# First stage of a two-level patch and window attention by quarters of x, with the first head's weights loaded ahead of part of the others

### What is the reference?

```python
fl = _ln(xf, pn_g, pn_b)                       # patches, 1024 features each
pw = _attn(fl, Wqk_p, PDH)                     # 8 heads of 128
pv = _heads(fl @ Wv_p)
pf = pw @ pv + _dwconv(pv, conv_p_w, conv_p_b)
pf = _merge(pf) @ Wout_p
ww = _attn(_ln(pl, pln_g, pln_b), Wqk_w, WDH)  # pl: x pooled by 4 by 4, one token a window
wv = _heads(_ln(xw, wn_g, wn_b) @ Wv_w)        # a window as one token of 16384 features
wf = nds @ wv + _dwconv(wv, conv_w_w, conv_w_b)     # nds: ww off its diagonal, scaled
wfeat = diag_scaled @ pfh + _merge(wf) @ Wout_w     # diag_scaled: its diagonal; pfh: pf by heads
y = wfeat + x                                  # back in image order
out = conv2(relu(conv1(y))) + y
```

### Which lines change?

x arrives in four quarters, on top of the issue list, and the convolutions' taps are loaded by ScalarE's queue. The sums over 8 columns are made by pairwise additions of each quarter (`sum2`, `sum4`, `sum8`) in place of two reductions and two accumulated products, and the means are two products, one for each half. Centring and squaring go by quarters, and centring reads the means from PSUM. The division by the deviation is one instruction for each quarter; the patches' scale moves from VectorE into ScalarE's activation. The patches' high parts come in one block after both halves are divided, then the full values. In `ORDER` the first head's three weights stand after the first 8 of the 16 window query and key weights, and these three are loaded first. TensorE computes the first head's key and query products with high patches, then the first 8 window products, then the key and query products with low patches, then the values, then the other 8 window products. `x_out`, the rows beside the core's half, is no longer loaded (256 KB) but copied from `x_sb` by ScalarE after the second head.

```diff
@@ -65,11 +65,17 @@
 
 
 BEFORE_Q, BEFORE_V = 2, 3
-ORDER = [("wqk_w", k) for k in range(QKW)]
+ORDER = [("wqk_w", k) for k in range(QKW // 2)] + [(w, 0) for w in ("w_k", "w_q", "w_v")] + [("wqk_w", k) for k in range(QKW // 2, QKW)]
+
+LOADED_FIRST = [ORDER.index((w, 0)) for w in ("w_k", "w_q", "w_v")]
+LOADED_FIRST += [n for n in range(len(ORDER)) if n not in LOADED_FIRST]
 for _h in range(H):
     _wv = [("wv_w", _h * PER_HEAD + k) for k in range(PER_HEAD)]
     _a, _b = (0, 0) if _h in (0, H - 1) else (BEFORE_Q, BEFORE_Q + BEFORE_V)
-    ORDER += [("w_k", _h)] + _wv[:_a] + [("w_q", _h)] + _wv[_a:_b] + [("w_v", _h)] + _wv[_b:]
+    if _h == 0:
+        ORDER += _wv
+    else:
+        ORDER += [("w_k", _h)] + _wv[:_a] + [("w_q", _h)] + _wv[_a:_b] + [("w_v", _h)] + _wv[_b:]
 OUT_P_AT = [0, 4, 12, 28]
 CONV2_AT, TRANSPOSE_AT, CONV1_AT = 0, 1, 6
 LAST_CONV1_AT = 3
...
@@ -509,15 +517,15 @@
                 sp.wait_ge(s_used, last + 1)
                 sp.dma_start(out_p[k % 2][:, :], a["wout_p"][k]).then_inc(s_out_p[k % 2], 16)
 
-            for v in range(2):
-                sp.dma_start(taps_in[0:C, v, :].rearrange("p (w k) -> p w k", w=3), a["wc"][v]).then_inc(s_taps, 16)
-            for n in range(2):
-                sp.dma_start(x_sb[:, n * WS:(n + 1) * WS, :], a["x"][:, n * WS:(n + 1) * WS, :]).then_inc(s_x[n], 16)
+            for q in range(4):
+                sp.dma_start(x_sb[:, q * 2 * PS:(q + 1) * 2 * PS, :], a["x"][:, q * 2 * PS:(q + 1) * 2 * PS, :]).then_inc(s_x[q], 16)
+            for n in LOADED_FIRST[:3]:
+                ring_load(n)
             sp.dma_start(consts[:, :], a["consts"]).then_inc(s_const, 16)
-            for n in range(PLACE["wv_w", WVW - 1] + 1):
+            for n in LOADED_FIRST[3:]:
                 ring_load(n)
-                if n == 3 * QKW:
-                    sp.dma_start(x_out[0:64, :, :], a["x_out"]).then_inc(s_xout, 16)
+            for n in range(len(LOADED_FIRST), PLACE["wv_w", WVW - 1] + 1):
+                ring_load(n)
             for n in range(WOW):
                 if n in OUT_P_AT:
...
@@ -660,11 +668,9 @@
             ins.then_inc(s_tpe, 1)
 
             pe.wait_ge(s_meanw, 1)
-            pe.wait_ge(s_sum4, 2)
-            for e in range(2):
-                sums = sum4[:, :, :].rearrange("p (j e) r -> p j e r", e=2)[:, :, e, :]
-                ins = mm(tokens(banks[B_MEAN][:, :]), mean_w[:, :], sums, start=e == 0, stop=e == 1)
-            ins.then_inc(s_mean, 1)
+            for n in range(2):
+                pe.wait_ge(s_sum, 2 * (n + 1))
+                mm(tokens(banks[B_MEAN[n]][:, 0:4 * XB]), mean_w[:, :], sum8[:, 4 * n:4 * n + 4, :], start=True, stop=True).then_inc(s_mean, 1)
...
@@ -673,13 +679,13 @@
             ins.then_inc(s_pooled, 1)
 
-            pe.wait_ge(s_plq, 1)
-            mm(banks[B_PL][:, 0:WT], mean_w[:, :], pl_sum[:, :], start=True, stop=True).then_inc(s_plv, 1)
-            def project(o, which, h, tok):
+            def project(o, which, h, tok, products=range(3)):
 
                 n, slot, hi = split_slot(which, h)
-                pe.wait_ge(s_hi, n + 1)
-                for k, (w, t) in enumerate(((hi[:, :], fl_hi), (ring_lo[:, slot, :], fl_hi), (hi[:, :], fl_lo))):
+                for k in products:
+                    w, t = ((hi[:, :], fl_hi), (ring_lo[:, slot, :], fl_hi), (hi[:, :], fl_lo))[k]
+                    if k == 0:
+                        pe.wait_ge(s_hi, n + 1)
                     if k == 1:
                         pe.wait_ge(s_lo, n + 1)
                     if n == 0 and k == 2:
@@ -687,20 +693,21 @@
                     for f in range(PS):
                         ins = mm(o, w[:, f * D:f * D + D], t[:, f, :].rearrange("p (g t) -> p g t", t=GT)[:, :, tok],
                                  start=k == 0 and f == 0, stop=k == 2 and f == PS - 1)
-                ins.then_inc(s_used, 1)
-
-            def project_k(h):
+                if k == 2:
+                    ins.then_inc(s_used, 1)
...
@@ -788,13 +795,13 @@
 
 
             for n in range(2):
-                pe.wait_ge(s_sqr, n + 1)
+                pe.wait_ge(s_sqr, 2 * (n + 1))
                 for f in range(PS):
                     ins = mm(banks[B_VAR[n]][:, 0:4 * XB].rearrange("p (x r) -> p x r", x=4), mean_w[:, :],
                              patch_column(sq, f)[:, 4 * n:4 * n + 4, :], start=f == 0, stop=f == PS - 1)
                 ins.then_inc(s_var, 1)
-            for qk in range(2):
-                window_qk(qk * QKW // 2)
+            pe.wait_ge(s_plq, 1)
+            mm(banks[B_PL][:, 0:WT], mean_w[:, :], pl_sum[:, :], start=True, stop=True).then_inc(s_plv, 1)
 
             for h in range(H):
                 wv_slots = iter(range(h * PER_HEAD, (h + 1) * PER_HEAD))
@@ -805,15 +812,24 @@
 
 
 
-                project_k(h)
-                if 0 < h < H - 1:
-                    window_projections(BEFORE_Q)
-                project_q(h)
-                if 0 < h < H - 1:
-                    window_projections(BEFORE_V)
+                if h == 0:
+                    project_k(h, (0, 1))
+                    project_q(h, (0, 1))
+                    window_qk(0)
+                    project_k(h, (2,))
+                    project_q(h, (2,))
+                else:
+                    project_k(h)
+                    if h < H - 1:
+                        window_projections(BEFORE_Q)
+                    project_q(h)
+                    if h < H - 1:
+                        window_projections(BEFORE_V)
                 if h == 2:
                     window_transpose_nds()
                 project_v(h)
+                if h == 0:
+                    window_qk(QKW // 2)
                 scores(h)
...
@@ -962,15 +980,15 @@
-            act.wait_ge(s_mean, 1)
-            af(mean_s[:, :], banks[B_MEAN][:, :], ACT.Copy).then_inc(s_meanc, 1)
-            act.wait_ge(s_pooled, 1)
-            for n in range(2):
-                act.wait_ge(s_cent, n + 1)
-                af(sq[:, n * WS:n * WS + WS, :], xc[:, n * WS:n * WS + WS, :], ACT.Square).then_inc(s_sqr, 1)
-                if n == 0:
-                    act.wait_ge(s_plv, 1)
-                    af(plstd[:, :], banks[B_PL][:, 0:WT], ACT.Sqrt, bias=eps[:, :]).then_inc(s_plstd, 1)
+            for q in range(4):
+                at = slice(q * 2 * PS, (q + 1) * 2 * PS)
+                act.wait_ge(s_cent, q + 1)
+                af(sq[:, at, :], xc[:, at, :], ACT.Square).then_inc(s_sqr, 1)
+                if q % 2 == 1:
+                    n = q // 2
+                    act.wait_ge(s_mean, n + 1)
+                    af(mean_s[:, n * 4 * XB:(n + 1) * 4 * XB], banks[B_MEAN[n]][:, 0:4 * XB], ACT.Copy).then_inc(s_meanc, 1)
+
@@ -983,32 +1001,32 @@
                 af(hi[:, :], ring[:, slot, :], ACT.Copy).then_inc(s_hi, 1)
 
 
-            act.wait_ge(s_const, 16)
+            def patches(out, n, f):
+
+                src = unnormed(n, f).rearrange("p x (k b) -> p x k b", b=BL)
+                return af(normed(out, n, f), src, ACT.Identity, bias=consts[:, PNB + f:PNB + f + 1], scale=consts[:, PNG + f:PNG + f + 1])
+
+            split_high("w_k", 0)
             act.wait_ge(s_tmain, 1)
-            def patches(out, n, f):
-
-                src = unnormed(n, f).rearrange("p x (k b) -> p x k b", b=BL)
-                return af(normed(out, n, f), src, ACT.Identity, bias=consts[:, PNB + f:PNB + f + 1])
-
             for n in range(2):
                 act.wait_ge(s_var, n + 1)
                 af(rstd[:, n * 4 * XB:(n + 1) * 4 * XB], banks[B_VAR[n]][:, 0:4 * XB], ACT.Sqrt, bias=eps[:, :]).then_inc(s_std, 1)
-                if n == 1:
-                    for f in range(PS // 2):
-                        patches(fl_full, 0, f).then_inc(s_full, 1)
+                if n == 0:
+                    split_high("w_q", 0)
+                    split_high("w_v", 0)
+            act.wait_ge(s_plv, 1)
+            af(plstd[:, :], banks[B_PL][:, 0:WT], ACT.Sqrt, bias=eps[:, :]).then_inc(s_plstd, 1)
+            act.wait_ge(s_const, 16)
+            act.wait_ge(s_pooled, 1)
+            for n in range(2):
+                act.wait_ge(s_div, 2 * (n + 1))
                 for f in range(PS):
-                    if n == 1 and f == PS // 2:
-                        split_high("w_k", 0)
-                    act.wait_ge(s_div, n * PS + f + 1)
                     patches(fl_hi, n, f).then_inc(s_fl, 1)
-            for f in range(PS // 2, PS):
-                patches(fl_full, 0, f).then_inc(s_full, 1)
+            for n in range(2):
+                for f in range(PS):
+                    patches(fl_full, n, f).then_inc(s_full, 1)
             act.wait_ge(s_wvar, 1)
             af(wrstd[:, :], wrstd[:, :], ACT.Sqrt, bias=eps[:, :], scale=1.0 / NP).then_inc(s_wstd, 1)
-            for f in range(PS):
-                patches(fl_full, 1, f).then_inc(s_full, 1)
-            split_high("w_q", 0)
-            split_high("w_v", 0)
@@ -1076,10 +1094,20 @@
-            act.wait_ge(s_used, QKW)
```

(102 more changed lines are left out.)

### Where does the old version spend its time?

One profiled execution on the slowest core, in us unless ns is written; L12 is line 12 of the kernel. 1 busy time (PEld: TensorE's weight loads), 2 busy tenths in 40 slices (PEclk: granted clock), 3 DMA queues, 4 the chain that ended last, 5 costly groups with the idle time before them and its releaser, 6 DMA issues.

```text
span 442.8 us, 7910 instructions; the slowest of 8 cores (440.7 to 442.8 us)
## 1 busy us (share of the span) xinstructions
PE 386.9 (87%) x3222; PEld 272.3 (61%) x3222; DVE 228.1 (52%) x501; ACT 143.9 (33%) x415; POOL 43.5 (10%) x84
## 2 busy tenths in 40 slices
PE   5569599999999999999999989748867959978986
PEld 4256396776785876776867658446843835845552
DVE  1588836915907609339185382975163071352331
ACT  3137806114205113132151323325153242442222
POOL 7700000000000000000000001600320020004000
PEclk9969878888888888889999989959888997998999
DMA  7999999999999999999999999999999999999911
GB/s 186 327 346 335 314 322 309 334 333 329 327 326 340 335 329 305 343 340 340 295 346 343 334 295 346 333 345 332 314 341 337 332 342 314 343 337 329 323 61 33
DMA packets 35428, 138.32 MB, mean 312 GB/s; under 512 B 4016, under 2 KB 4704, under 8 KB 34624
## 3 DMA queue, kind: packets, MB, share of 16 engines
q1 hardware_dynamic: 35120, 137.13, 94.0%
q0 software_dynamic: 272, 0.69, 0.4%
HBM read 136.75 MB, written 1.05 MB: 311 GB/s over the span
## 4 chain that ended last, share of the span: by engine, by line
PE 67%; DVE 19%; DMA 10%; ACT 3%; issue 1%; SPq 0%; DVEq 0%; ACTq 0%
PE pb L688 25%; PE pb L748 11%; PE pb L859 7%; PE pb L901 5%; PE pb L871 4%; DMA ring<-in_w_k 4%; DVE acc L1270 4%; DMA out_ring<-in_wout_w 4%; PE pb L912 2%; DVE y_sb L1367 2%; PE pb L719 2%; DMA x_sb<-in_x 2%; DVE sum L1170 2%; PE pb L739 2%; PE pb L896 1%; PE pb L793 1%
## 5 line engine op out<-in xcount | busy, mean ns | idle before, releaser
L748 PE MATMUL pb<-ring,xs 128*32 128x256 f32 x1024 | 72.3, 420 | 0.0
L1270 DVE SCALAR_TENSOR_TENSOR acc<-vT,consts,acc 128x528 f32<-128x528 f32 (+1 forms) x64 | 56.6, 884 | 1.7
L1258 DVE TENSOR_REDUCE st<-pb 80x4 f32<-80x512 f32 x8 | 5.5, 686 | 86.4 <-PE pb L719 86.4
L688 PE MATMUL pb<-fl_hi,w_hi 128*128 128x512 f32 (+1 forms) x176 | 45.8, 407 | 2.7 <-ACT fl_hi L991 2.4
L748 PEld LDWEIGHTS pb<-ring,xs 128*32 128x32 f32 x1024 | 30.7, 116 | 25.7 <-issue 6.4
L688 PE MATMUL pb<-fl_hi,ring_lo 128*128 128x512 f32 (+1 forms) x192 | 46.2, 387 | 0.0
L688 PE MATMUL pb<-fl_lo,w_hi 128*128 128x512 f32 (+1 forms) x176 | 42.6, 389 | 3.3 <-DVE fl_lo L1242 3.3
L688 PEld LDWEIGHTS pb<-fl_hi,w_hi 128*128 128x128 f32 x176 | 33.0, 210 | 16.7 <-issue 8.4
L871 PE MATMUL pb<-out_ring,wfT 128*32 128x320 f32 x512 | 40.9, 445 | 2.7 <-DMA out_ring<-in_wout_w 2.7
L688 PEld LDWEIGHTS pb<-fl_hi,ring_lo 128*128 128x128 f32 x192 | 37.2, 208 | 5.4
L688 PEld LDWEIGHTS pb<-fl_lo,w_hi 128*128 128x128 f32 x176 | 33.8, 206 | 8.8 <-DVE fl_lo L1242 3.8
(11 more groups left out here) (202 smaller groups left out, 562.1 us busy)
## 6 DMA issues: line engine op xcount, KB each, us to landing
ring<-in_wv_w SPq DMA_DIRECT2D x128, 512.0 KB, 16.2
out_ring<-in_wout_w SPq DMA_DIRECT2D x64, 640.0 KB, 18.4
ring<-in_wqk_w SPq DMA_DIRECT2D x16, 512.0 KB, 18.3
ring<-in_w_k SPq DMA_DIRECT2D x8, 512.0 KB, 14.6
ring<-in_w_q SPq DMA_DIRECT2D x8, 512.0 KB, 13.9
ring<-in_w_v SPq DMA_DIRECT2D x8, 512.0 KB, 12.1
out_p<-in_wout_p SPq DMA_DIRECT2D x4, 1024.0 KB, 16.1
x_sb<-in_x SPq DMA_DIRECT2D x2, 1024.0 KB, 8.7
```

Source lines behind the costliest of these rows:

```text
L688: ins = mm(o, w[:, f * D:f * D + D], t[:, f, :].rearrange("p (g t) -> p g t", t=GT)[:, :, tok], start=k == 0 and f == 0, stop=k == 2 and f ...
L748: ins = mm(banks[B_WV][WT * j:WT * j + WT, 0:256], xs[:, q % (2 * PER_HEAD), :], w[:, 256 * j:256 * j + 256], start=q == 0, stop=q == WVW - 1)
L1270: done(v.scalar_tensor_tensor(out=fo, in0=fi, scalar=consts[:, DWP + t:DWP + t + 1], in1=fo, op0=ALU.mult, op1=ALU.add))
```

### What were the times without the change?

| what | value |
|---|---|
| time, median of 3 runs | 450.86 us (449.46 to 451.09) |
| span of the profiled execution, slowest core | 442.8 us (cores 440.7 to 442.8) |
| TensorE matmul busy | 386.9 us, 87% |
| VectorE busy | 228.1 us, 52% |
| ScalarE busy | 143.9 us, 33% |
| GpSimd busy | 43.5 us, 10% |
| read from HBM | 136.75 MB |
| chain of waits, share of the span | PE 67%, DVE 19%, DMA 10%, ACT 3%, issue 1% |
| mean granted TensorE clock, by core | 0.882 to 0.887 of full speed |

### What was predicted before the run?

Took DMA transfers and compute as limits side by side; some 8 us of empty DMA engines, less 0.9, 0.8 and about 2 us, ends transfers some 4 us later: 454.5 us, range 447 to 460 us, slower by over 0.5% at 0.60.

### Did it help?

The edit cost 1.5% of the run time.

The changed kernel takes 457.85 us (median of 4 runs, 455.4 to 458.58), against 450.98 us for the kernel before on the same chip: a ratio of 1.0151, with a 95% interval of 1.0119 to 1.0183. The other 3 runs of the kernel before have a median of 450.86 us, so the changed kernel is slower by 7.0 us, and it lies inside the predicted range.

A forecast was written before the change was run, and what follows sets the result against it.

The forecast's parts named there:

- transfers bound the kernel: From about 11 to 420 us: DMA engines nine tenths busy or more at some 330 GB/s, beside a compute limit.
- the first stage would be some 8 us shorter: Before the first head's projections: 5 us from sums and means, some 3 from squares, centring and patches; products near 38.5 us.
- the first fill lands near 40 us: Ring of 19 slots: the first fill, with x and constants 12.2 MB, lands about 40 us, against 41 before.
- the first slot comes free near 47 us: Ring: window products stand behind two products each of keys and queries, about 8 us; next bytes flow near 48.5 us.
- some 8 us of transfer would be lost: After the first fill: DMA engines stay empty for some 8 us until slots come back.
- 2 us of small gaps: In the transfers: earlier releases close small gaps, about 2 us taken off the loss.
- the load dropped and the earlier x: Start and transfers: 256 KB not loaded saves 0.8 us at 330 GB/s; x asked for some 0.9 us earlier.

### Why was the prediction right, and where its sum fell short?

The main cause: the change puts the first 8 window query and key products behind two products each of the first head's keys and queries, so no slot of the 19-slot ring is given back while the first fill runs out. The queue's next load is issued at 47.57 us on the slowest core, in place of 37.24 us, and in 42 to 48 us that core's DMA engines move 5 GB/s where the kernel before has 321. Counting as lost the time by which the bytes moved in 36 to 78 us fall short of 331 GB/s, the rate of the kernel before from 90 to 300 us, the changed kernel loses 8.1 us in mean of its cores, the kernel before 0.8 us. With the 8 window products alone moved back ahead the ratio to the kernel before fell from 1.0151 to 1.0023, and with all 16 ahead to 0.9963. In the kernel before, with nothing but all 16 of these products moved behind the first two key products, it rose to 1.0292. The products' order alone is enough to make such a loss.

Point by point:

- That transfers bound the kernel, so that time gained on TensorE does not reach the end: right. The changed kernel's first key products start 8.6 us earlier and it ends 7.0 us later; the version with all 16 window products ahead starts them 5.5 us later than the changed kernel and is 1.9% faster by the ratios. After the loss, the chain of waits goes through weight transfers at seven places, from 63 us on, where that of the kernel before has two, from 236 us on.
- That the first stage would be some 8 us shorter, with products from 38.5 us: right, 37.84 us. Of the 8.6 us gained, 4.6 stand at the centring (16.24 in place of 20.89 us), where 5 were forecast for the sums and means, and 4.0 behind it, where 3 were forecast.
- That the first fill lands near 40 us and the first slot comes free near 47 us: right, but on the slowest core two errors nearly cancel. The products start 0.7 us earlier than forecast, and the two products each of keys and queries take 9.0 us in place of 8, since TensorE's granted clock is at half when they start. By core the first load after the fill is issued at 44.9 to 47.6 us.
- That some 8 us of transfer would be lost: right in mean (8.1 us), but it differs by core, from 5.6 to 11.2 us, and the metric is the slowest core. In the changed kernel's 4 runs the slowest core lies 3.8 us above the mean of the cores; in 33 runs of the kernel before on the two other chips it lies 2.2 us above it. The prediction has no term for these 1.6 us.
- That 2 us of small gaps of the kernel before would be won back: this term was mis-sized. They came to 0.8 us in 36 to 78 us, where the change acts. This is 1.2 us of the 3.4 us by which 457.85 us lies above the 454.5 us forecast. Another 0.7 us went in rounding: 8 less 0.9, 0.8 and 2 is 4.3 us, which added to 450.9 gives 455.2 us. What is left is about the size of the spread of the cores, but no run took it by itself.
- That the load dropped and the earlier x are worth 1.7 us: not refuted, but the 0.9 us for the earlier x is too large. With hardly any transfer time lost, the change is faster than the kernel before by 0.37% (0.12 to 0.63), 1.6 us. The 0.6 us that this version loses less than the kernel before are in it, which leaves 1.0 us (about 0 to 2.2) for the two, and they were not run apart. The bytes moved by 36 us bear on the x: 10.58 MB in the kernel before, 10.69 to 10.79 in the four versions of the changed kernel on the other chips, which is 0.3 to 0.6 us of transfer. (The changed kernel's own traced execution, with its lower rate, had moved 10.46 MB.)

A rival was that the loss lies in a wait of TensorE's: in 60 to 90 us it stood 13.0 us behind ScalarE, which waited in order for the second head's key weights. With that step of ScalarE's moved behind its copies for the first head the ratio stayed at 1.0156. TensorE then went on and waited for the window weights instead, since these too had not landed. A wait of 13 us on the chain was a symptom: whatever is read next is late when the transfers are.

A run with six of the loads behind the first fill cut from 512 to 32 KB, so with old contents in their slots, gained 3.4 us and not the 8.9 us of their bytes. With a limit on the compute side less than 3 us was expected, so this run alone decides little. The engines stood still longer instead, since the queue was short of free slots there. Bytes saved are worth their time only where the queue has something else to fetch.

On the rate itself, the Trainium skill (HBM Reference, Specifications (TRN2)) gives about 358 GB/s for each core when both of a pair stream. The measured rate decides here, and it is lower: 331 GB/s from 90 to 300 us in the kernel before, at a DMA share of 1.00. The advice in the Trainium skill (Perfetto Trace Analysis, Optimization Strategy), to find the gaps on the most contended resource and then what each of them waits for, is what leads to the cause here: the gap is in the DMA slices, and what it waits for is an instruction of TensorE.

### What carries over to other kernels?

Where weights stream through a ring, the order of the products is also the order in which slots come back, so ask of each reordering when the first slot is released against when the fill that is under way runs out. If the DMA share is full to the end, count every us in which the queue has nothing to fetch as about a us of the kernel, and don't credit an earlier start of TensorE that doesn't bring releases forward. Products whose weights fill many slots and that need little else belong at the front.

### What did the runs show of the hardware?

TensorE's clock delayed the first free slot. In the changed kernel's slowest core TensorE stands idle for 10.2 us before the first key products, and the granted clock is at 0.50, the 1.2 GHz level, in 36 to 42 us: the first 8 of these products take 3.78 us and the next 3.18. The slowest core of the kernel before takes 2.39 and 2.27. The difference, 2.3 us, is an estimate of the delay, and so of a part of the loss. It is not a cost of the change alone: in the kernel before three of the eight cores take 3.47 to 3.78 us for their first 8 as well, though all eight were idle for 2.4 to 2.9 us before them. Core 2 is one of these:

```profile
45.94 3.78 PE L688 MATMUL pb<-fl_hi,w_hi 128*128 128x512 f32 x8 [2.43 <-ACT fl_hi L991]
```

There the slots are given back before these products, and the slow clock costs no transfer time: core 2 moves 337 and 321 GB/s in the two windows from 42 to 54 us. The Trainium skill (TensorE: Matmul & The Clock Gate, What's actually happening) says that the slow clock is the idle state and that activity lifts it. The changed kernel's trace agrees, with 0.50 in 36 to 42 us and 1.00 in 48 to 60 us. Being busy did not always give the full clock: the slowest core of the kernel before was busy without a break from 60 to 198 us at a mean granted clock of 0.81.

The mean clock of a whole execution does not tell the time. The kernel before ran at 0.919 in mean of its runs on one chip and at 0.897 on another, and took 445.1 and 445.2 us. Nor does a higher clock follow from the loss: the traced executions show 0.913 to 0.927 by core in the changed kernel and 0.882 to 0.887 in the kernel before, but with the window products late the kernel before ran at 0.903, below its 0.919 with nothing moved on the same chip.

The level of a time can differ between executions by as much as this change costs: the kernel before took 450.9 us beside the changed kernel and 444.9 to 445.0 us on the two other chips. The cause was not looked for. The one traced execution of the changed kernel moved 327 to 328 GB/s on each core from 90 to 300 us, the six other traced executions 328 to 332.
